# Layer 0's FFN outputs between its units, layer 1's weight split on ScalarE and VectorE, the own tokens' sum spread, activation tables loaded ahead

### What is the reference?

```python
# layer 0, cross attention: SiLU instead of softmax
attn = silu(where(mask == 0, NEG_INF, (q @ k.T) * SCALE)); out = (attn @ v) @ Wo.T
# layer 0, FFN: ternary weights and a low-rank term, 256 -> 1024 -> 256
h = bitlinear(x, w_fc) + gate * (x @ v.T @ fast_b.T @ u.T)
r = maximum(h, 0); y = bitlinear(r * r, w_proj)
# layer 1, self attention: q and k divided by their norm over all 256 columns, then 16 heads of 16
q, k, v = split(x @ qkv_w.T); attn = softmax(l2norm(q) @ l2norm(k).T * scale / temperature)
out = (attn @ v) @ proj_w.T + proj_b
# layer 1, cross attention (softmax), then experts with sigmoid gates
```

### What was edited?

Five moves. (1) TensorE forms the first half's output tiles 0 to 3 behind units 3, 4, 6 and 7 of the second half; VectorE takes the first pair's statistics behind unit 4 of that half. (2) The high part of `wkv1P` and the fills of KQ and projp go from GpSimd to ScalarE, behind the last square; the low part goes to VectorE, ahead of the last pair's statistics. (3) The own tokens' sum is cut in four steps between the tiles of the key loop. (4) A one-column activation loads the Silu, Exp and Sigmoid tables ahead of their use. (5) In layer 0's cross attention the low-rank weights are prepared ahead of the last pair's statistics, not behind the last normalisation.

```diff
+OUT_AFTER = (3, 4, 6, 7)
 # TensorE
+            def ffn_out(t):
+                u, j = t // 2, t % 2
+                if j == 0:
+                    if g.claim(V):
+                        pe.wait_ge(V.free, g.space(V))
+                    slot[0] = g.bank(V)
+                    pe.wait_ge(sq_ready, HT * (u // 2 + 1))
+                q = P * (2 * (u % 2) + j)
+                ins = accumulate(slot[0][:, D * j:D * j + D],
+                                 [(SQ[:, u // 2, i, k, q:q + P], W2P[:, k]) for k in range(HT) for i in range(2)])
+                if j == 1:
+                    ins.then_inc(V.full, 1)
...
                     mark("relu", A)
+                    if n == 1 and m in OUT_AFTER:
+                        ffn_out(OUT_AFTER.index(m))
             own_turned = []
-            for u in range(U):
+            for u in range(U // 2, U):
                 if u == U - 1:
                     turn(0, X)
...
+                ffn_out(2 * u)
+                ffn_out(2 * u + 1)
 # GpSimd
-            pool.wait_ge(SO.full, NH * DC)
-            pool.memset(projp, 0.0).then_inc(projp_zero, 1)
-            pool.memset(KQ[:, :, :, DK:32], 0.0).then_inc(kq_zero, 1)
-            pool.wait_ge(kq_zero, 1)
-            pool.memset(KQ[:, 0:2, :, DK:DK + 1], 1.0).then_inc(kq_zero, 1)
-            pool.wait_ge(ld_wqkv1, 16)
             pool.wait_ge(A.full, g.total(A, marks["relu"][-1]))
-            next_w(pool.tensor_copy(wkv1P[:, 0], wqkv1[:, :, D:3 * D]), 3)
-            pool.tensor_tensor(wkv1P[:, 1], wqkv1[:, :, D:3 * D], wkv1P[:, 0].bitcast(F32), ALU.subtract).then_inc(wkv1_split, 2)
 # ScalarE
             for n in range(NH):
+                if n == 1:
+                    act.activation(warmed[:, 0:1], ones[:, 0:1], ACT.Silu)
...
+            act.wait_ge(A.full, g.total(A, marks["relu"][-1]))
+            act.wait_ge(ld_wqkv1, 16)
+            act.activation(wkv1P[:, 0], wqkv1[:, :, D:3 * D], ACT.Copy).then_inc(w_step, 1)
+            zero = ones[:, 0:1].unsqueeze(2)
+            pads = KQ.rearrange("p s h c -> p (s h) c")
+            act.activation(pads[:, :, DK:32], zero.to_broadcast([P, 4 * H, 32 - DK]), ACT.Copy, scale=0.0).then_inc(kq_zero, 1)
+            act.activation(projp, zero.to_broadcast([P, 4, D]), ACT.Copy, scale=0.0).then_inc(projp_zero, 1)
+            act.wait_ge(kq_zero, 1)
+            act.activation(pads[:, 0:2 * H, DK:DK + 1], zero.to_broadcast([P, 2 * H, 1]), ACT.Copy).then_inc(kq_zero, 1)
             evac_T(0)
...
                     split_evac(t - 2)
+                if t == T + 1:
+                    act.activation(warmed[:, 1:2], ones[:, 0:1], ACT.Exp)
...
+            act.activation(warmed[:, 2:3], ones[:, 0:1], ACT.Sigmoid)
             evac_own(18, 20)
 # VectorE
                     if q is not None and u == U - 1:
                         split_T(0)
+                        if mid:
+                            mid()
                     stats(u, q, scale=scale)
...
-            norm_all(X, V, after=between_turns)
+            norm_all(X, V, mid=low_rank, after=lambda: low_query(0, 0))
...
                 tt(SQ[:, n, 1, m], sqf[:, k % 2], SQ[:, n, 0, m].bitcast(F32), ALU.subtract).then_inc(sq_ready, 1)
-
-            norm_all(X, V, scale=sc2)
+                if k == HT + OUT_AFTER[1]:
+                    stats(0, V, scale=sc2)
+            stats(1, V, scale=sc2)
+            normalise(0, X)
+
+            def low_weights():
+                dve.wait_ge(w_step, 3)
+                tt(wkv1P[:, 1], wqkv1[:, :, D:3 * D], wkv1P[:, 0].bitcast(F32), ALU.subtract).then_inc(wkv1_split, 2)
+
+            norm_all(X, V, mid=low_weights, scale=sc2, first=2)
-            for u in range(U):
+            def own_tokens(u):
...
             for t in range(T + 1):
+                if 1 <= t <= U:
+                    own_tokens(t - 1)
+                if t == U + 1:
+                    for j in range(TO):
+                        dve.tensor_copy(KQ[:, 2 + j, :, DK:DK + 1], negc[:].unsqueeze(2))
                 dve.wait_ge(rqk_ready, (t + 1))
```

More of the change, by code:

```diff
@@ L121, in decoder @@
         nhalf = sb("nhalf", [32])
+        warmed = sb("warmed", [3])
         st = sb("st", [T, 6])
@@ L1283, in _ @@
                 rstd_unit()
-            def next_w(ins, n):
-                ins.then_inc(w_step, 1)
-                pool.wait_ge(w_step, n)
             for u in range(U):
                 rstd_unit()
-            pool.wait_ge(SO.full, NH * DC)
-            pool.memset(projp, 0.0).then_inc(projp_zero, 1)
-            pool.memset(KQ[:, :, :, DK:32], 0.0).then_inc(kq_zero, 1)
-            pool.wait_ge(kq_zero, 1)
-            pool.memset(KQ[:, 0:2, :, DK:DK + 1], 1.0).then_inc(kq_zero, 1)
-            pool.wait_ge(ld_wqkv1, 16)
             pool.wait_ge(A.full, g.total(A, marks["relu"][-1]))
-            next_w(pool.tensor_copy(wkv1P[:, 0], wqkv1[:, :, D:3 * D]), 3)
-            pool.tensor_tensor(wkv1P[:, 1], wqkv1[:, :, D:3 * D], wkv1P[:, 0].bitcast(F32), ALU.subtract).then_inc(wkv1_split, 2)
             pool.memset(V32[:, :, :, DK + 1:32], 0.0).then_inc(v_zero, 1)
@@ L1682, in split_T, with norm_all @@
                    XT[:, 0, :, PAD + 256 * u:PAD + 256 * u + 256].bitcast(F32), ALU.subtract).then_inc(V.free, 1)
-            def norm_all(dst, q=None, loaded=False, before=None, after=None, scale=None):
-                for u in range(U):
+            def norm_all(dst, q=None, loaded=False, before=None, after=None, mid=None, scale=None, first=0):
+                for u in range(first, U):
                     if loaded:
@@ L1876, in low_query @@
                 stt(qL[:, m, cut], g.bank(V), cols[:, 6 + m:7 + m], qH[:, m, cut].bitcast(F32), ALU.add, ALU.subtract).then_inc(V.free, 1)
-            def between_turns():
-                low_rank()
-                low_query(0, 0)
-            norm_all(X, V, after=between_turns)
+            norm_all(X, V, mid=low_rank, after=lambda: low_query(0, 0))
             low_query(0, 1)
@@ L1928, in _ @@
                 if u < U - 1:
-                    ins.then_inc(dve_step, g.step())
-                    dve.wait_ge(dve_step, g.steps())
-            ins.then_inc(own_ready, 1)
+                    done(ins)
+                else:
+                    ins.then_inc(own_ready, 1)
             dve.wait_ge(v_zero, 2)
             dve.wait_ge(kq_zero, 2)
-            for j in range(TO):
-                dve.tensor_copy(KQ[:, 2 + j, :, DK:DK + 1], negc[:].unsqueeze(2))
             for t in range(T + 1):
+                if 1 <= t <= U:
[3 more added lines that the diff above has]
+                        dve.tensor_copy(KQ[:, 2 + j, :, DK:DK + 1], negc[:].unsqueeze(2))
                 dve.wait_ge(rqk_ready, (t + 1))
```

### What does the profiler show before the change?

The page is one execution under the profiler, slowest core; times in us unless marked ns, Lnnn a source line. Parts: engine busy times, 40 slices in busy tenths (PEclk is TensorE's granted clock), DMA queues, the critical chain, the costliest instruction groups (busy, mean ns, idle before and its releaser), DMA issues.

```text
span 439.8 us, 7244 instructions; the slowest of 8 cores (431.7 to 439.8 us)
## 1 busy us (share of the span) xinstructions
PE 385.5 (88%) x2851; PEld 275.4 (63%) x2851; DVE 277.7 (63%) x577; ACT 200.7 (46%) x432; POOL 114.4 (26%) x127
## 2 busy tenths in 40 slices
PE   2899989978889999978998998869899987899994
PEld 1467878545566668954355787757445545568883
DVE  5599997767777736876978899773022358333403
ACT  2576422286666616227902990135878506222100
POOL 3480010067867653200003023235100013010000
PEclk9999999999999999999999999899999999988887
DMA  7670034000000000000020000002400098000000
GB/s 201 205 241 0 0 109 132 1 1 1 2 1 9 1 1 3 0 29 1 1 72 12 14 1 0 0 1 39 102 1 3 26 264 261 1 1 0 0 1 24
DMA packets 17963, 19.43 MB, mean 44 GB/s; under 512 B 6402, under 2 KB 15277, under 8 KB 17930
## 3 DMA queue, kind: packets, MB, share of 16 engines
q1 hardware_dynamic: 16042, 16.34, 12.9%
q10 hardware_dynamic: 1888, 2.63, 2.1%
HBM read 18.71 MB, written 0.26 MB: 43 GB/s over the span
## 4 chain that ended last, share of the span: by engine, by line
PE 41%; DVE 24%; issue 15%; ACT 10%; POOL 6%; DMA 2%; SPq 0%; POOLq 0%; DVEq 0%; ACTq 0%
PE PS L415 24%; DVE R L1900 4%; PE PS L915 4%; ACT R L1567 3%; DVE R L1914 3%; POOL R L1255 3%; PE PS L634 3%; ACT R L1452 2%; DMA R<-in_xT_dram 2%; DVE nm L1798 2%; DVE st L1631 2%; PE PS L618 2%; PE PS L594 2%; POOL XT L1272 1%; DVE XT L1681 1%
## 5 line engine op out<-in xcount | busy, mean ns | idle before, releaser
L1210 POOL TENSOR_TENSOR rstd<-ve,nhalf 128x2 f32<-128x2 f32 (+1 forms) x20 | 15.3, 767 | 191.3 <-DVE ve L1638 182.8
L1452 ACT ACTIVATE R<-PS,nm 128x256 f32<-128x256 f32 x80 | 36.7, 473 | 27.2 <-DVE nm L1798 25.7
L1255 POOL TENSOR_TENSOR R<-R,rs 128x1024 f32<-128x1024 f32 x20 | 37.6, 1892 | 33.9 <-DVE rs L1805 33.9
L415 PE MATMUL PS<-R 128*128 128x256 f32 (+1 forms) x168 | 44.0, 420 | 2.1 <-ACT R L1467 0.7
L415 PEld LDWEIGHTS PS<-R 128*128 128x128 f32 x168 | 33.9, 205 | 10.8 <-issue 1.8
L1798 DVE TENSOR_REDUCE nm<-PS 128x4 f32<-128x1024 f32 x20 | 24.4, 1225 | 16.5 <-PE PS L594 9.3
L1567 ACT ACTIVATE R<-PS 128x1024 f32<-128x1024 f32 x32 | 31.0, 1021 | 7.1 <-PE PS L915 7.0
L1815 DVE COPY R<-PS 128x512 f32<-128x512 f32 x40 | 27.3, 687 | 10.2 <-PE PS L618 10.1
L634 PE MATMUL PS<-R 128*64 128x128 f32 x320 | 26.3, 285 | 3.2 <-DVE R L1815 3.1
L618 PE MATMUL PS<-ident,R 128*128 128x128 f32 x160 | 25.8, 285 | 3.6 <-POOL R L1255 3.6
L425 PE MATMUL PS<-zeros 128*128 128x512 bf16 x111 | 27.5, 383 | 0.0
(11 more groups left out here) (272 smaller groups left out, 818.8 us busy)
## 6 DMA issues: line engine op xcount, KB each, us to landing
R<-in_K_rwkv_dram SPq DMA_DIRECT2D x2, 1024.0 KB, 12.1
R<-in_V_rwkv_dram SPq DMA_DIRECT2D x2, 1024.0 KB, 16.6
R<-in_wqkv_l_dram SPq DMA_DIRECT2D x3, 512.0 KB, 11.3
R<-in_fside_dram SPq DMA_DIRECT2D x2, 616.0 KB, 8.4
X<-in_x_dram SPq DMA_DIRECT2D x4, 256.0 KB, 4.9
R<-in_xT_dram SPq DMA_DIRECT2D x1, 1024.0 KB, 9.5
R<-in_w_fcT_dram SPq DMA_DIRECT2D x1, 1024.0 KB, 9.5
R<-in_w_projT_dram SPq DMA_DIRECT2D x1, 1024.0 KB, 11.9
```

The source lines that it names most:

```text
L415: ins = mm(dst, lhsT, rhs, start=(first and i == 0), stop=(last and i == len(pairs) - 1))
L1255: pool.tensor_tensor(E[:, i % 2, h:h + 4], E[:, i % 2, h:h + 4], rs[:, i % 2, h:h + 4].unsqueeze(2).to_broadcast([P, 4, KEYS]), ALU.mult). ...
L1452: ins = act.activation(E[:, i % 2, x], s[:, e, j], ACT.Exp, bias=nm[:, i % 2, x:x + 1], accum_out=sm[:, i % 2, x:x + 1])
```

### What were the times without the change?

| | before |
|---|---|
| time, median of 3 runs | 437.84 us (437.66 to 455.7) |
| the profiled execution's own time | 441.69 us |
| its span in the trace (slowest core, core 2) | 439.8 us |
| spans of the eight cores | 431.7 to 439.8 us |
| mean granted clock of the cores | 0.972 to 0.994 |
| PE busy | 385.5 us (88%) |
| DVE busy | 277.7 us (63%) |
| ACT busy | 200.7 us (46%) |
| POOL busy | 114.4 us (26%) |

### What did the forecast say?

The bound was taken to pass from VectorE, which paces layer 0's FFN units, to TensorE and back. Terms 2.6 + 3.0 + 1.3 + 0.4 = 7.3 us took 437.84 to 430.5 us, range 427 to 435.5 us.

### Did it help?

The edit saved 2.4% of the run time.

| | before | after |
|---|---|---|
| time, median | 438.25 us (4 runs) | 427.57 us (4 runs) |
| ratio to before, 95% interval | | 0.9756 [0.9735, 0.9777] |
| the profiled execution's own time | 441.69 us | 426.75 us |
| spans of the eight cores | 431.7 to 439.8 us | 424.2 to 425.0 us |
| mean granted clock of the cores | 0.972 to 0.994 | 0.997 to 0.999 |

The account below looks back on a forecast made before the run.

Parts of the forecast that it names:

- The own tokens' sum: Between last split and layer 1's first key: spread over later steps it fits VectorE's pauses, TensorE's idle 3.4 us closes; 3.0 us gain.
- The FFN's moves: Layer 0's FFN up to the projections: moving the weight split off GpSimd and interleaving output units gain 2.6 us net.
- 2.9 us of VectorE's time recovered: Layer 0's FFN: two VectorE operations stretched during GpSimd's weight split return to normal, about 2.9 us, spent on first-pair statistics.
- the split's low half: Weight split's low-part subtraction, now on VectorE: a cost estimated at 1.3 us, set against the recovered time.
- the vanished wait: TensorE's wait for the first normalised pair between its two remaining output units should vanish; with some clock, worth 1 us.
- the 1 us of clock: TensorE's two remaining output units: perhaps part of the lower clock (0.76) vanishes; 1 us together with the wait.
- Silu load: Between finished scores and the first Silu: the table load of 1.28 us disappears whole, counted as 1.3 us.
- Exp load: At the first Exp: the table load overlapped the first scores of 1.15 us, so only some 0.4 us counts.
- Sigmoid load and low-rank move: Loading the Sigmoid table ahead and moving the low-rank work earlier: both counted as nothing.
- The strongest way to the other side: Denser TensorE work gets a lower clock in later stages, moved VectorE work delays the squares; everything taken back, 439 us.
- the clock near the end: Granted clock near the kernel's end, which differed between cores; the range of 427 to 435.5 us allowed for it.

### Why was the prediction right in direction and range, and short by 3.4 us?

Forecast were a gain of 7.3 us and 430.5 us; measured were 10.7 us and 427.57 us. The losses named here come from runs that undo one part of the changed kernel; each is good to about 1.4 us.

The main cause: VectorE is relieved of two delays between layer 0's FFN and layer 1's first key, and TensorE's clock no longer falls behind the larger of them. With the own tokens' sum put back in one piece the kernel took 431.98 us and lost 5.5 of the 10.7 us; with both FFN moves undone it took 429.62 us and lost 2.6 us; without the tables loaded ahead 429.32 us and 2.0 us. Together that is 10.1 us. The traces agree: from the cross attention's first scores to the first Exp the changed kernel gains 7.7 us over the cores of before that kept their clock behind the sum, close to the 7.3 us of the forecast, and 10.2 to 10.3 us over the four that lost it there.

- *The own tokens' sum, forecast 3.0 us: the term that was mis-sized.* The forecast counted the 2.8 us on VectorE and TensorE's idle 3.4 us once, as time that closes up. The traces give 2.9 us for that. It put at nothing what TensorE does after the gap: on four cores of the kernel before, the granted clock was 0.50 for about 6 us behind it, and the way from the first key to the Exp table load took 19.5 to 19.6 us instead of 17.0. The forecast's rows were those of core 2, which kept 1.00 behind the same gap and was the slowest only by a clock of 0.81 near the end. Since the slowest core sets the time, a loss on some of the cores counts: the four took 435.1 to 436.4 us in that execution, the two cores without either loss 431.7 and 432.8. Filling the same gap with useless matmuls brought the time from 431.98 to 429.97 us with the clock at 1.00 on all cores. The Trainium skill, "TensorE: Matmul & The Clock Gate", section "What's actually happening", puts it so: "the default state is throttled, and activity releases the throttle"; the trace agrees on four cores, with 1.00 before the gap and 0.50 behind it, while the other four kept 1.00.
- *The FFN's moves, forecast 2.6 us net (2.9 us of VectorE's time recovered, 1.3 us spent on the split's low half, 1 us for a vanished wait and some clock): right in size.* Undone, they cost 2.6 us; the two traces show 3.1 us in this stage, and 0.3 us more ahead of it, where GpSimd's fills had slowed VectorE's normalisation (four operations in 2.81 us before, 1.38 us after). The reason was the one given, GpSimd slowing VectorE: operations of 0.69 us took up to 2.8 us while GpSimd subtracted, in three kernels out of three that left the split there. The Trainium skill, "Advanced Engine Details and Errata", section "GPSIMD Details", says that GpSimd shares a read and a write interface with VectorE and conflicts with operations that read two SBUF inputs; the stretched squares read two, and the trace agrees.
- *The interleaving, to which the forecast gave the vanished wait and the 1 us of clock: not needed for it.* With the outputs only after all units the kernel took 426.6 us, a ratio to before of 0.9759 against 0.9756. TensorE has 12 us of output units in hand there, waits only 0.6 us for the first normalised pair and keeps its clock on all cores; it is VectorE's freed time that removes the wait. The stage even is 1.1 us shorter there (33.0 against 34.1 us), since in the changed kernel VectorE runs out of work and waits 1.01 us for the third output pair.
- *Silu load 1.3 us: right* (1.28 us between the traces, 2.0 us by undoing, with a wide interval). *Exp load 0.4 us: too much*, 0.07 us; already in the trace of before the first scores ended at 309.90 us and the load at 310.00. *Sigmoid load and low-rank move, nothing: right in the traces.* The first Sigmoid comes 8.2 us earlier, as the first Exp does, and across the low-rank work the distance of the two traces doesn't grow (0.62 us ahead of it, 0.54 us behind). Neither was undone by itself.
- *The strongest way to the other side, denser TensorE work answered by a lower clock and squares delayed by the VectorE work between them, for 439 us: its first half went the other way.* The mean clock of the cores rose to 0.997 and more. Its second half is there and small: with the first pair's statistics among them the squares end 2.7 us later than with the outputs after all units, which is what the 1.1 us above come from.
- *Luck.* The time fell into the range of 427 to 435.5 us, but 0.6 us from its lower end, and the range had been left wide for the clock near the end; what decided was the clock in the middle. That the kernel would be faster by over 2%, as it was, had been given a chance of 0.27 only.

What stays open: why two cores of the profiled execution of before held 0.81 for the last 50 us, and why of several cores with the same wait some lose their clock and others don't. No run here settles either.

### What carries over to other kernels?

Look at an engine's delay twice where it leaves TensorE idle: once for the wait, and once for the slower matmuls that can follow, which showed here as 2.0 us on top of 2.9 us and, with the split alone on GpSimd, as 2.6 us on top of 2.9 us. Look for them on every core and not only on the slowest of one trace. Where such a gap can't be closed, matmuls on zeros in it are a cheap test and a partial cure. Judge each part of a combined change by undoing it in the end state: interleaving looked like the main move and was worth nothing, and together with the old split it made things worse (6.0 us lost against 2.6).

### What did the runs show of the hardware that was not expected?

The same 2.9 us lost on VectorE cost 6.0 us in one order of TensorE's work and 2.6 us in the other. An idle time of 3.64 us was followed by one output unit of 5.55 to 6.71 us at a lower clock on all eight cores (4.07 us at 1.00). An idle time of 1.39 us was followed by 4.07 us at 1.00, and a second wait, of 1.9 us soon behind that one, by 5.57 us on all eight cores of the kernel before, but on one core of eight with both FFN moves undone. The lower clock isn't granted alike to all cores that show the same gap: before the change it fell behind the sum's gap on four cores of eight, with the sum put back on all eight.
